# A causal convolution of four taps in gated linear attention: from twelve matmuls an image to three matmuls, a scaled copy out of PSUM and nine multiply-adds

## The chip, the cores and the metric

One core of a Trainium2 chip. The metric is the device time of one execution in microseconds (us); lower is better.

## The reference, cut to what matters

The model is gated linear attention, then an attention layer with a mixture of experts, a second attention layer, and the mixture again. Only the front of the gated linear attention matters here. Sixteen images of 256 tokens by 128 features are layer-normalised and projected to q, k and v; each goes through a causal convolution over the last four tokens, channel by channel, and a silu:

```python
def _short_conv(x, w):                      # w: one row of KS = 4 taps per channel
    xp = jnp.pad(x.transpose(0, 2, 1), ((0, 0), (0, 0), (w.shape[-1] - 1, 0)))
    y = jax.lax.conv_general_dilated(xp, w, (1,), 'VALID', ..., feature_group_count=D)
    return jax.nn.silu(y).transpose(0, 2, 1)

q = _short_conv(hidden_states @ Wq, qconv_w)
k = _short_conv(hidden_states @ Wk, kconv_w)
v = _short_conv(hidden_states @ Wv, vconv_w)
```

Then q and k are rotated by position, and four heads read a gated state in two passes (keys, a softmax, values); the result is normalised, gated, projected and added to the input.

## The kernel before

Everything up to about 551 us of the profiled execution is gated linear attention; then come the attention layers and the experts, which the change leaves alone but for two tile names. Each engine has its own instruction stream, written out by hand, and semaphores join them. Each stream runs the same `step(b, c, r)`: the second half of image `b` and the first half of the next image `c` are interleaved in it. There are 17 such steps: the first has only a first half, the last only a second half, 15 have both.

An image's tokens lie along the free dimension (T = 256) for q, k and v, with the channels in the 128 partitions. So TensorE can do the convolution with the projection: at the start VectorE multiplies the weights `g_w` by each tap (twelve products of 128x128 into `g_wc`, L1682), and `project` then accumulates, for each of q, k and v, four matmuls of the transposed image `g_xnT` shifted by 0 to 3 tokens (L500). `g_xnT` has three columns of zeros ahead of the image for this. A matmul of f32 shows as two records, so an image's convolution is 24 records of 128x256. q and k go to PSUM bank 0, v to the second half of bank 3.

In the order of a step that has both halves:

- TensorE: reads the keys of `b` (L477 to L479), turns the image `c` (L487), projects s and the gate (L495), the convolution (L500), turns the softmax product `g_pv` of `b` (`turn_p`, L465), sums (L514 to L516, they need the exponential E), values of heads 0 and 1 (L458 and L459), rotation of q and k (L520), values of heads 2 and 3, turn of v (L525), output of `b` (L542 to L544), keys of `c` (L458 and L459 with `g_qk`), output projection (L559, L563).
- ScalarE: copy of the turned E, copy of the turned image, exponential of the key scores, tanh of the gate (L437), tanh of q and k (L439), tanh of v (L441), the exponential E (L443), copy `g_pT` of the turned `g_pv` (L446), which the values wait for, copy of the turned v, copy of the output.
- VectorE: layer norm, key scores, clip, gate, softmax up to `g_pv` (L300), silu of q and k from the tanh and PSUM (`silu_qk`, L309 and L312), causal masks of the values of heads 0 and 1 (L335), silu of v (`silu_v`, L315), rotation, masks of heads 2 and 3, squares of the output (L342 to L346), masks of the keys, gate, a reciprocal (L331), residual.

`g_wc` and its neighbour `g_cw` (the taps, spread over all partitions) serve later, in the attention layers, as the fourth pair of buffers of a ring.

Of the kernel before, what the change touches and what calls it, by code (L numbers as in the profile page):

```python
# [14 lines left out]
P = 128  # L15
# [51 lines left out]
def build(nc, io):  # L67
    with ExitStack() as ctx:
        def sb(name, shape, dt=F32):
            return ctx.enter_context(nc.sbuf_tensor(name, shape, dt))  # L70
# [5 lines left out]
        def sig(name, per):  # L76
# [15 lines left out]
        g_cw = sb("g_cw", [P, 3 * KS * P])  # L92
        g_wc = sb("g_wc", [P, 3 * KS * P])
# [22 lines left out]
        a_qs.append(g_wc[:, 0:NG * T // 2].bitcast(BF16))  # L116
        a_ks.append(g_cw[:, 0:NG * T // 2].bitcast(BF16))
# [47 lines left out]
        loaded, stacked_const, constants, taps, zeroed = (ctx.enter_context(nc.semaphore(n)) for n in (  # L165
            "loaded", "stacked_const", "constants", "taps", "zeroed"))
# [13 lines left out]
            (g_w[:], io["g_w"]), (g_cw[:], io["g_cw"].to_broadcast([P, 3 * KS * P])), (g_wsg[:], io["g_wsg"]),  # L180
# [11 lines left out]
        N_LOAD, N_CONST = 16 * len(loads), 5 + 2 * len(RING)  # L192
# [3 lines left out]
            st=2, mv=2, ve=1, rstd=1, xn=2, xT=1, xnT=1, qk=1, v=1, sg=1, eqkv=2, qkv=2, eg=2,  # L196
# [58 lines left out]

        def gla_vector(dve):
# [49 lines left out]

            def silu_qk(c):
                dve.wait_ge(G["eqkv"].sem, G["eqkv"].at(c, 2))
                nc.vector.scalar_tensor_tensor(g_qkv[:, 0:2 * T], g_e[:, 0:2 * T], 1.0, ps[0][:],  # L309
                                               ALU.add, ALU.mult).then_inc(G["qkv"].sem, 1)  # L310
                dve.wait_ge(G["qkv"].sem, G["qkv"].at(c, 1))
                nc.vector.tensor_tensor(g_qk[:], g_qkv[:, 0:2 * T], cos[:], ALU.mult).then_inc(G["qc"].sem, 1)  # L312

            def silu_v(c):
                nc.vector.scalar_tensor_tensor(g_qkv[:, 2 * T:], g_e[:, 2 * T:], 1.0, ps[3][:, T:2 * T],  # L315
                                               ALU.add, ALU.mult).then_inc(G["qkv"].sem, 1)
# [47 lines left out]
            def step(b, c, r):  # L364
# [10 lines left out]
                if first:  # L375
                    silu_qk(c)
# [44 lines left out]
        def gla_scalar(act):  # L421
            def step(b, c, r):
# [10 lines left out]
                if first:  # L433
# [4 lines left out]
                    act.wait_ge(G["qk"].sem, G["qk"].at(c, 1))  # L438
                    nc.scalar.activation(g_e[:, 0:2 * T], ps[0][:], ACT.Tanh, scale=0.5).then_inc(G["eqkv"].sem, 1)  # L439
                    act.wait_ge(G["v"].sem, G["v"].at(c, 1))  # L440
                    nc.scalar.activation(g_e[:, 2 * T:], ps[3][:, T:2 * T], ACT.Tanh, scale=0.5).then_inc(G["eqkv"].sem, 1)  # L441
                    act.wait_ge(G["clip"].sem, G["clip"].at(c, TB))
                    nc.scalar.activation(g_Es[q], g_sc[:], ACT.Exp).then_inc(G["E"].sem, 1)  # L443
                if second:
                    act.wait_ge(G["tP"].sem, G["tP"].at(b, 1))
                    nc.scalar.copy(g_pT[:], ps[7][:]).then_inc(G["pT"].sem, 1)  # L446
# [9 lines left out]
        def gla_tensor(pe):  # L456
# [33 lines left out]
            def project(c):  # L490
# [7 lines left out]
                for n, out in enumerate((ps[0][:, 0:T], ps[0][:, T:2 * T], ps[3][:, T:2 * T])):  # L498
                    for s in range(KS):
                        ins = nc.tensor.matmul(out, g_wc[:, (n * KS + s) * P:(n * KS + s + 1) * P], g_xnT[:, s:s + T],  # L500
                                               start=(s == 0), stop=(s == KS - 1))
# [1150 lines left out]
        def _(pool):  # L1652
# [5 lines left out]
            nc.gpsimd.memset(g_xnT[:, 0:PAD], 0.0).then_inc(constants, 1)  # L1658
            for r in RING:
                nc.gpsimd.memset(a_va[r][:], 0.0).then_inc(constants, 1)  # L1660
            pool.wait_ge(constants, 4 + len(RING))
# [14 lines left out]
        def _(dve):  # L1676
            dve.wait_ge(loaded, N_LOAD)
            dve.wait_ge(constants, N_CONST)
            for n in range(3):
                for s in range(KS):  # L1680
                    c = (n * KS + s) * P
                    nc.vector.tensor_tensor(g_wc[:, c:c + P], g_w[:, n * P:(n + 1) * P], g_cw[:, c:c + P], ALU.mult).then_inc(taps, 1)  # L1682
# [22 lines left out]
        def _(pe):  # L1705
            pe.wait_ge(loaded, N_LOAD)
            pe.wait_ge(constants, N_CONST)
            pe.wait_ge(taps, 3 * KS)
# [104 lines left out]
```

## Time and profile before

| what | us |
|---|---|
| three runs | 2122.36, 2126.42, 2136.61 |
| their median | 2126.42 |
| the profiled execution | 2122.31 |
| its span, first to last instruction | 2120.40 |
| TensorE busy in it | 1662.1 |
| VectorE busy in it | 1136.7 |
| ScalarE busy in it | 713.2 |

A busy share is an average over stages with different limits, so the stage is read by itself. PE in the rows is TensorE, DVE VectorE, ACT ScalarE. PEclk is the share of TensorE's full clock of 2.4 GHz that was granted: 1.00 or 0.50, and something between where a stretch holds both.

### The profile page before, as it was taken

How to read it: one execution, taken by the hardware profiler on the slowest of the kernel's cores; microseconds unless marked ns; L12 is line 12 of the kernel's file. 1: busy time of each engine (PE TensorE's matmuls, PEld its weight loads, DVE VectorE, ACT ScalarE, POOL GpSimd, SP SyncE). 2: the span in 40 equal slices, each digit the busy share in tenths (PEclk: the TensorE clock that was granted, in tenths of full speed). 3: DMA queues.
4: the chain of work that ended last, by engine and by line, in shares of the span. 5: the costliest groups of instructions: out<-in, count | busy, mean ns of one | idle time of the engine just before them, and what ended most of it. 6: DMA issues, size and time to landing. Idle time of an engine off the chain costs nothing.

```text
span 2120.4 us, 39599 instructions
## 1 busy us (share of the span) xinstructions
PE 1662.1 (78%) x11828; PEld 1037.2 (49%) x11829; DVE 1136.7 (54%) x3020; ACT 713.2 (34%) x1476; POOL 576.7 (27%) x1059
## 2 busy tenths in 40 slices
PE   3888888898347777786695899999827877878498
PEld 2777777776224444443473344444313444444266
DVE  2566566656256667662343555555237666765233
ACT  0111111111025555552340344444404444555143
POOL 1001001000223444432243222222033444442234
PEclk9766776766567888885796799999957777887599
DMA  5000000000223333310225233333042333331122
GB/s 178 1 0 0 0 0 0 0 0 1 52 64 78 75 81 77 84 47 16 83 81 129 52 72 72 75 69 68 12 89 62 72 72 73 81 76 32 36 81 59
DMA packets 125168, 116.66 MB, mean 55 GB/s; under 512 B 17255, under 2 KB 107885, under 8 KB 125028
## 3 DMA queue, kind: packets, MB, share of 16 engines
q1 hardware_dynamic: 119396, 102.34, 21.0%
q0 software_dynamic: 5632, 12.63, 1.7%
q8 instruction: 66, 1.08, 0.2%
q14 instruction: 74, 0.61, 0.1%
HBM read 61.13 MB, written 53.65 MB: 54 GB/s over the span
## 4 chain that ended last, share of the span: by engine, by line
PE 67%; DVE 11%; issue 10%; POOL 6%; ACT 4%; SPq 1%; DMA 1%; POOLq 0%; DVEq 0%; ACTq 0%
PE ps L1217 5%; PE ps L1170 5%; PE ps L500 4%; PE ps L1482 4%; PE ps L1221 4%; PE ps L1496 3%; PE ps L1175 3%; PE ps L1236 3%; PE ps L1182 2%; PE ps L495 2%; PE ps L1143 2%; PE ps L1177 2%; PE ps L1250 2%; PE ps L1487 2%; PE ps L1144 1%
## 5 line engine op out<-in xcount | busy, mean ns | idle before, releaser
L1064 ACT ACTIVATE a_P<-ps 128x512 f32<-128x512 f32 (+1 forms) x384 | 215.6, 564 | 217.3 <-PE ps L1191 211.8
L703 DVE TENSOR_REDUCE a_nm<-ps 128x2 f32<-128x512 f32 x256 | 170.3, 686 | 110.9 <-PE ps L1182 107.8
L703 DVE TENSOR_REDUCE g_e<-ps 128x2 f32<-128x512 f32 x256 | 170.5, 685 | 93.7 <-PE ps L1182 92.7
L707 DVE TENSOR_REDUCE g_e<-ps 128x3 f32<-128x384 f32 x256 | 141.9, 557 | 137.0 <-PE ps L1182 132.0
L1186 PE MATMUL ps<-a_qs,a_ks 57*128 57x256 bf16 x576 | 168.7, 299 | 0.6
L1182 PE MATMUL ps<-a_ks,a_qs 54*128 54x256 bf16 x576 | 167.3, 311 | 0.0
L1175 PE MATMUL ps<-a_ks,a_qs 54*128 54x256 bf16 x384 | 112.7, 315 | 69.5 <-DVE a_nm L703 53.0
L1191 PE MATMUL ps<-a_qs,a_ks 57*128 57x256 bf16 (+1 forms) x576 | 155.4, 276 | 0.0
L888 POOL TENSOR_SCALAR a_ve<-a_mv 128x2 f32<-128x2 f32 x112 | 24.6, 220 | 340.5 <-DVE a_mv L650 339.4
L1175 PEld LDWEIGHTS ps<-a_ks,a_qs 54*128 54x128 bf16 x384 | 36.1, 97 | 160.9 <-DVE a_nm L703 69.6
L877 POOL DMA_INDIRECT row_sorted<-a_row,a_pr x64 | 65.6, 1024 | 180.8 <-DVE a_pr L635 171.0
L1064 ACT ACTIVATE g_rt<-ps 128x512 f32<-128x512 f32 (+1 forms) x96 | 53.9, 562 | 165.2 <-PE ps L1191 164.9
L1236 PE MATMUL ps<-ident,g_A 128*128 128x128 f32 x384 | 59.8, 307 | 53.5 <-ACT a_va L1046 24.3
L414 POOL TENSOR_SCALAR g_sv<-g_ss 128x8 f32<-128x8 f32 x16 | 3.1, 197 | 351.1 <-DVE g_ss L346 351.1
L1170 PE MATMUL ps<-later_k,identb 128*128 128x384 bf16 x256 | 91.5, 359 | 8.6 <-DVE g_e L707 8.5
L500 PE MATMUL ps<-g_xnT,g_wc 128*128 128x256 f32 x384 | 96.7, 413 | 0.0
L500 PEld LDWEIGHTS ps<-g_xnT,g_wc 128*128 128x128 f32 x384 | 83.3, 217 | 22.0 <-issue 9.7
L1482 PE MATMUL ps<-m_w,g_o 128*128 x160 | 87.9, 632 | 1.9 <-issue 1.2
L1170 PE MATMUL ps<-later_q,identb 128*128 128x384 bf16 x256 | 85.8, 335 | 1.0 <-ACT a_P L1064 0.8
L891 POOL TENSOR_TENSOR a_rs<-a_ve,neg_half 128x2 f32<-128x2 f32 x112 | 80.8, 722 | 20.5 <-POOL a_ve L888 20.5
L1064 ACT ACTIVATE g_qk<-ps 128x512 f32<-128x512 f32 (+1 forms) x96 | 53.8, 560 | 80.0 <-PE ps L1191 79.7
L1236 PEld LDWEIGHTS ps<-ident,g_A 128*128 128x128 f32 x384 | 47.9, 157 | 66.3 <-issue 48.7
(306 smaller groups left out, 4799.6 us busy)
## 6 DMA issues: line engine op xcount, KB each, us to landing
qk_parts<-a_pt SPq DMA_DIRECT2D x192, 96.0 KB, 2.3
qk_parts<-a_pt SPq DMA_DIRECT2D x288, 64.0 KB, 2.1
a_qs<-qk_parts SPq DMA_DIRECT2D x72, 192.0 KB, 3.7
a_ks<-qk_parts SPq DMA_DIRECT2D x72, 192.0 KB, 4.3
g_A<-row_sorted SPq DMA_DIRECT2D x40, 128.5 KB, 2.1
g_B<-row_sorted SPq DMA_DIRECT2D x40, 128.5 KB, 2.1
g_wc<-qk_parts SPq DMA_DIRECT2D x24, 192.0 KB, 3.9
g_cw<-qk_parts SPq DMA_DIRECT2D x24, 192.0 KB, 4.2
```

Source lines behind the costliest of these rows:

```text
L500: ins = nc.tensor.matmul(out, g_wc[:, (n * KS + s) * P:(n * KS + s + 1) * P], g_xnT[:, s:s + T], start=(s == 0), stop=(s == KS - 1))
L703: nc.vector.tensor_reduce(a_nms[r % 2].rearrange("p (t h) -> p t h", t=TB)[:, :, slot(h)], ps[h % 2][:].rearrange("p (t c) -> p t c", t=TB ...
L707: nc.vector.tensor_reduce(a_m3s[r % 2][:, 3 * slot(h):3 * slot(h) + 3], ps[h % 2][:, 0:CAUSAL].rearrange("p (t c) -> p t c", c=P), AXX, AL ...
L1064: nc.scalar.activation(a_P[h % NP][:, 0:W], ps[2 + h % 2][:, 0:W], ACT.Exp).then_inc(S["PT"].sem, 1)
L1170: nc.tensor.matmul(out[:, 0:CAUSAL], identb[:], later[:], start=True, stop=False)
L1175: nc.tensor.matmul(out[:, 0:T], q[:, 0:P], kk, start=True, stop=True)
L1182: nc.tensor.matmul(out[:, cols], q[:, P:T], kk, start=ffn, stop=True).then_inc(S["S"].sem, 1)
L1186: nc.tensor.matmul(out[:, 0:T], kk[:, 0:P], q, start=ffn, stop=ffn)
L1191: nc.tensor.matmul(out[:, last[0]], kk[:, P:T], last[1], start=ffn, stop=True).then_inc(S["ST"].sem, 1)
L1217: nc.tensor.matmul(bank[col:col + VA, c:c + T], va[:, 0, h, :], a_P[h % NP][:, 0:T], start=True, stop=not ffn)
L1236: ins = nc.tensor.transpose(ps[6 + t][:, quad * P:(quad + 1) * P], a_oT[:, quad * T + t * P:quad * T + (t + 1) * P], ident[:])
L1482: nc.tensor.matmul(ps[r][:], m_zT[r], m_w1[:, bass.ds(e * HID, HID)], start=True, stop=True).then_inc(M["h"].sem, 1)
```

## The change

The projection is done once for q, k and v: three matmuls (six records) instead of twelve. ScalarE copies each out of PSUM twice: as it is, into `g_pre` behind three columns of zeros, and multiplied by the last tap of each channel, into `g_conv`. VectorE then adds the three earlier taps in place, each a multiply-add of a shifted `g_pre` by one scalar per channel. The silu reads `g_conv` instead of PSUM. In ScalarE's order the two tanh of q, k and v move behind the exponential E and wait for the taps; in VectorE's order the nine multiply-adds stand between the softmax and `silu_qk`. The twelve products at the start go, and the load of the taps becomes one of 12 numbers per partition.

```diff
-        g_cw = sb("g_cw", [P, 3 * KS * P])
-        g_wc = sb("g_wc", [P, 3 * KS * P])
+        g_pre, g_conv = sb("g_pre", [P, 4 * T]), sb("g_conv", [P, 4 * T])
+        g_tap = sb("g_tap", [P, 3 * KS])
...
-            (g_w[:], io["g_w"]), (g_cw[:], io["g_cw"].to_broadcast([P, 3 * KS * P])), (g_wsg[:], io["g_wsg"]),
+            (g_w[:], io["g_w"]), (g_tap[:], io["g_tap"]), (g_wsg[:], io["g_wsg"]),
...
+        def before(n):
+
+            return g_pre[:, n * (PAD + T):(n + 1) * (PAD + T)]
...
+            def taps(c, n):
+                for s in range(KS - 1):
+                    if s == 0:
+                        dve.wait_ge(G["pre"].sem, G["pre"].at(c, n + 1))
+                        dve.wait_ge(G["tap0"].sem, G["tap0"].at(c, n + 1))
+                    else:
+                        dve.wait_ge(G["tap"].sem, G["tap"].at(c, (KS - 1) * n + s))
+                    own = g_conv[:, n * T:(n + 1) * T]
+                    nc.vector.scalar_tensor_tensor(own, before(n)[:, s:s + T], g_tap[:, n * KS + s:n * KS + s + 1], own,
+                                                   ALU.mult, ALU.add).then_inc(G["tap"].sem, 1)
+
             def silu_qk(c):
-                dve.wait_ge(G["eqkv"].sem, G["eqkv"].at(c, 2))
-                nc.vector.scalar_tensor_tensor(g_qkv[:, 0:2 * T], g_e[:, 0:2 * T], 1.0, ps[0][:],
+                dve.wait_ge(G["eqkv"].sem, G["eqkv"].at(c, 1))
+                nc.vector.scalar_tensor_tensor(g_qkv[:, 0:2 * T], g_e[:, 0:2 * T], 1.0, g_conv[:, 0:2 * T],
                                                ALU.add, ALU.mult).then_inc(G["qkv"].sem, 1)
...
             def silu_v(c):
-                nc.vector.scalar_tensor_tensor(g_qkv[:, 2 * T:], g_e[:, 2 * T:], 1.0, ps[3][:, T:2 * T],
+                dve.wait_ge(G["eqkv"].sem, G["eqkv"].at(c, 2))
+                nc.vector.scalar_tensor_tensor(g_qkv[:, 2 * T:], g_e[:, 2 * T:], 1.0, g_conv[:, 2 * T:3 * T],
                                                ALU.add, ALU.mult).then_inc(G["qkv"].sem, 1)
...
                 if first:
+                    for n in range(3):
+                        taps(c, n)
                     silu_qk(c)
...
-                    act.wait_ge(G["qk"].sem, G["qk"].at(c, 1))
-                    nc.scalar.activation(g_e[:, 0:2 * T], ps[0][:], ACT.Tanh, scale=0.5).then_inc(G["eqkv"].sem, 1)
-                    act.wait_ge(G["v"].sem, G["v"].at(c, 1))
-                    nc.scalar.activation(g_e[:, 2 * T:], ps[3][:, T:2 * T], ACT.Tanh, scale=0.5).then_inc(G["eqkv"].sem, 1)
+                    act.wait_ge(G["qkv"].sem, G["qkv"].at(c, 0))
+                    for n, made in enumerate((ps[0][:, 0:T], ps[0][:, T:2 * T], ps[3][:, T:2 * T])):
+                        act.wait_ge(G["v" if n == 2 else "qk"].sem, G["v" if n == 2 else "qk"].at(c, 1))
+                        nc.scalar.copy(before(n)[:, PAD:], made).then_inc(G["pre"].sem, 1)
+                        nc.scalar.activation(g_conv[:, n * T:(n + 1) * T], made, ACT.Identity,
+                                             scale=g_tap[:, (n + 1) * KS - 1:(n + 1) * KS]).then_inc(G["tap0"].sem, 1)
                     act.wait_ge(G["clip"].sem, G["clip"].at(c, TB))
                     nc.scalar.activation(g_Es[q], g_sc[:], ACT.Exp).then_inc(G["E"].sem, 1)
+                    act.wait_ge(G["tap"].sem, G["tap"].at(c, 2 * (KS - 1)))
+                    nc.scalar.activation(g_e[:, 0:2 * T], g_conv[:, 0:2 * T], ACT.Tanh, scale=0.5).then_inc(G["eqkv"].sem, 1)
+                    act.wait_ge(G["tap"].sem, G["tap"].at(c, 3 * (KS - 1)))
+                    nc.scalar.activation(g_e[:, 2 * T:], g_conv[:, 2 * T:3 * T], ACT.Tanh, scale=0.5).then_inc(G["eqkv"].sem, 1)
...
-                    for s in range(KS):
-                        ins = nc.tensor.matmul(out, g_wc[:, (n * KS + s) * P:(n * KS + s + 1) * P], g_xnT[:, s:s + T],
-                                               start=(s == 0), stop=(s == KS - 1))
+                    ins = nc.tensor.matmul(out, g_w[:, n * P:(n + 1) * P], g_xnT[:, PAD:], start=True, stop=True)
...
-            for n in range(3):
-                for s in range(KS):
-                    c = (n * KS + s) * P
-                    nc.vector.tensor_tensor(g_wc[:, c:c + P], g_w[:, n * P:(n + 1) * P], g_cw[:, c:c + P], ALU.mult).then_inc(taps, 1)
```

## Rows read from the trace of the kernel before

**Rows 1.** The first line of the page.
```profile
span 2120.4 us, 39599 instructions
```

**Rows 2.** Chain of waits over one middle step: start us, us, what, count.
```profile
243.57 2.90 PE ps L495 x4
246.47 5.91 PE ps L500 x24
...
255.84 1.05 PE ps L520 x2
...
275.25 0.98 PE ps L495
```

**Rows 3.** Timeline of that step: start us, us, engine, line, operation, tiles, count.
```profile
249.83 0.69 DVE L300 TENSOR_TENSOR g_pv<-g_ek,g_rz 128x512 f32<-128x512 f32 x1
...
252.20 0.60 PE L465 MATMUL ps<-ident,g_pv 128*128 128x128 f32 x4
252.40 0.38 ACT L441 ACTIVATE g_e<-ps 128x256 f32<-128x256 f32 x1 [1.13 <-PE ps L500]
...
252.68 0.62 ACT L443 ACTIVATE a_ks<-g_sc 128x512 f32<-128x512 f32 x1
...
253.20 0.58 ACT L446 COPY g_pT<-ps 128x512 f32<-128x512 f32 x1
...
253.44 0.67 PE L514 MATMUL ps<-a_ks,tri 128*128 128x256 f32 x2 [0.65 <-ACT a_ks L443]
...
254.91 0.71 PE L458 MATMUL ps<-g_pT,g_ET 64*128 64x256 f32 x4
...
255.86 1.02 DVE L335 TENSOR_TENSOR g_B<-ps,tri 128x384 f32<-128x384 f32 x2 [1.63 <-PE ps L459]
...
258.06 0.31 PE L542 MATMUL ps<-g_v,g_B 128*128 128x32 f32 x2
...
260.86 0.42 DVE L342 COPY g_o<-ps 128x256 f32<-128x256 f32 x1 [1.32 <-PE ps L544]
...
261.32 0.42 DVE L344 TENSOR_TENSOR g_sq<-g_o 128x256 f32<-128x256 f32 x1
```

**Rows 4.** Stretches of that step: us, busy time (xcount) by engine, then PEclk.
```profile
243.57:246.47 2.90, 2.90 (x5) 1.69 (x6) 1.04 (x2) 0.63 (x1) 0.00 (x0) 0.50 0.00 0
...
254.91:257.90 2.99, 2.99 (x20) 1.96 (x20) 1.95 (x4) 0.00 (x0) 0.00 (x0) 1.00 0.00 0
```

**Rows 5.** Stretches of the first and of the last step.
```profile
37.80:42.80 5.00, 2.61 (x10) 1.72 (x10) 3.10 (x5) 1.27 (x3) 0.00 (x0) 1.00 0.00 0
533.70:543.40 9.70, 8.93 (x40) 8.10 (x40) 2.04 (x4) 0.00 (x0) 0.00 (x0) 0.50 0.00 0
```

**Rows 6.** Timeline of the last step.
```profile
533.03 0.58 ACT L446 COPY g_pT<-ps 128x512 f32<-128x512 f32 x1 [3.62 <-PE ps L465]
...
533.75 1.23 PE L458 MATMUL ps<-g_pT,g_ET 64*128 64x256 f32 x4 [0.77 <-ACT g_pT L446]
...
535.41 1.02 DVE L335 TENSOR_TENSOR g_B<-ps,tri 128x384 f32<-128x384 f32 x2 [3.59 <-PE ps L459]
...
538.06 0.63 PE L542 MATMUL ps<-a_ks,g_B 128*128 128x32 f32 x2
...
543.42 0.42 DVE L342 COPY g_o<-ps 128x256 f32<-128x256 f32 x1 [4.64 <-PE ps L544]
```

**Rows 7.** Three VectorE lines: duration ns min/median/max, first and last start.
```profile
L315 DVE SCALAR_TENSOR_TENSOR g_qkv<-g_e,ps x16: 409/411/414, 39.6 to 509.3; 128x256 f32<-128x256 f32 x16
...
L289 DVE TENSOR_SCALAR g_sc<-ps x32: 414/420/426, 32.9 to 499.7; 128x256 f32<-128x256 f32 x32
...
L690 DVE TENSOR_SCALAR a_qk<-ps,a_colsb x16: 474/476/477, 1134.0 to 1458.6; 128x256 f32<-128x256 f32 x16
```

**Rows 8.** First 20 us (last: DMA share, GB/s); timeline of the start.
```profile
0.00:20.00 20.00, 0.00 (x0) 0.01 (x1) 0.00 (x0) 0.00 (x0) 4.59 (x17) 1.00 0.86 255
...
21.24 2.51 DVE L1682 TENSOR_TENSOR g_wc<-g_w,g_cw 128x128 f32<-128x128 f32 x12 [21.24 <-DMA region<-in_c_region_dram]
```

More of the change, by code:

```diff
@@ L115, in build @@
         a_qs, a_ks = ([sb(f"a_{n}s{r}", [P, NG * T], BF16) for r in range(3)] for n in "qk")
-        a_qs.append(g_wc[:, 0:NG * T // 2].bitcast(BF16))
-        a_ks.append(g_cw[:, 0:NG * T // 2].bitcast(BF16))
+        a_qs.append(g_pre[:, 0:NG * T // 2].bitcast(BF16))
+        a_ks.append(g_conv[:, 0:NG * T // 2].bitcast(BF16))
         a_va = [sb(f"a_va{r}", [P, TB * AH * VA]) for r in RING]
@@ L163, in build @@
         ps = [ctx.enter_context(nc.psum_tensor(f"ps{i}", [P, 512], F32)) for i in range(8)]
-        loaded, stacked_const, constants, taps, zeroed = (ctx.enter_context(nc.semaphore(n)) for n in (
-            "loaded", "stacked_const", "constants", "taps", "zeroed"))
+        loaded, stacked_const, constants, zeroed = (ctx.enter_context(nc.semaphore(n)) for n in (
+            "loaded", "stacked_const", "constants", "zeroed"))
         loaded_experts = ctx.enter_context(nc.semaphore("loaded_experts"))
@@ L191, in build @@
         loads = loads[:-2]
-        N_LOAD, N_CONST = 16 * len(loads), 5 + 2 * len(RING)
+        N_LOAD, N_CONST = 16 * len(loads), 7 + 2 * len(RING)
         G = {n: sig("g_" + n, p) for n, p in dict(
-            st=2, mv=2, ve=1, rstd=1, xn=2, xT=1, xnT=1, qk=1, v=1, sg=1, eqkv=2, qkv=2, eg=2,
+            pre=3, tap0=3, tap=9, st=2, mv=2, ve=1, rstd=1, xn=2, xT=1, xnT=1, qk=1, v=1, sg=1, eqkv=2, qkv=2, eg=2,
             sgt=2, rotd=1, qc=1, rs=1, qkr=1, clip=2, E=1, A=GH, Am=GH, Z=1, rz=1, ok=1, okz=1, mx=1, okm=1, ek=1,
@@ L1657, in _ @@
             nc.gpsimd.memset(blank[:, 0:2 * D], 0.0).then_inc(constants, 1)
-            nc.gpsimd.memset(g_xnT[:, 0:PAD], 0.0).then_inc(constants, 1)
+            for n in range(3):
+                nc.gpsimd.memset(before(n)[:, 0:PAD], 0.0).then_inc(constants, 1)
             for r in RING:
                 nc.gpsimd.memset(a_va[r][:], 0.0).then_inc(constants, 1)
-            pool.wait_ge(constants, 4 + len(RING))
+            pool.wait_ge(constants, 6 + len(RING))
             for r in RING:
@@ L1707, in _ @@
             pe.wait_ge(constants, N_CONST)
-            pe.wait_ge(taps, 3 * KS)
             gla_tensor(pe)
@@ L1790 @@
         "g_w": np.concatenate([spread(v[a + "Wq"]), spread(v[a + "Wk"]), v[a + "Wv"]], 1),
-        "g_cw": np.concatenate([w.reshape(1, KS * P) for w in taps], 1),
+        "g_tap": np.concatenate([w.T for w in taps], 1),
         "g_wsg": np.concatenate([v[a + "Ws"], v[a + "Wg"]], 1),
```

## The prediction, made before the changed kernel was run

> **What bounds the kernel now.** I read the page from the top, then the stage the change touches. The page gives one core and a span of 2120.4 us [rows 1], and TensorE as the busiest engine (the table above); the profiled execution's own time is 2122.31 us, so 1.9 us lie around the span, and it stands 4.11 us under the median of 2126.42 us. The gated linear attention fills the stretch from about 21 us to 551 us; the rest of the kernel runs none of the edited code, so the question is what one image costs here, sixteen times over.
>
> The chain of waits over one middle step shows that TensorE sets the end for most of it: it starts the gate projection L495 at 243.57 us, follows it with L500 (the convolution, 24 records) and reaches the next image's L495 at 275.25 us, a step of 31.68 us [rows 2]. L500 alone is 5.91 us of it. The timeline of the same step shows how tightly the other engines sit behind L500. I count from the L495 start as zero. VectorE finishes the softmax product g_pv at 6.95; TensorE, in L500 until 8.81, turns it only then (8.63 by the record starts); ScalarE does the tanh of v at 8.83, the exponential E at 9.11, the copy g_pT at 9.63 to 10.21; TensorE starts the values (L458) at 11.34; VectorE masks the first at 12.29; the output matmuls run from 14.49; VectorE copies their result at 17.29 [rows 3]. So L500 is on the path, but with little slack behind it: g_pv is ready only 1.9 us before L500 ends.
>
> The third view is the granted clock. In this step it is 0.50 (1.2 GHz) over L495 and 1.00 (2.4 GHz) over the values and the rotation; it rose in between, while TensorE was in L495 and L500 without a gap [rows 4]. The last step is the comparison that matters: it has the values and output of image 15 but no projections and no L500, and its clock is 0.50 all through [rows 5]. The same code there is much slower: copy to mask takes 1.66 us instead of 0.95, the output matmuls 5.36 us (538.06 to 543.42) instead of 2.80 us (258.06 to 260.86) [rows 3, 6].
>
> **The change, part by part.** *Removed from TensorE:* 18 of 24 L500 records, three quarters of 5.91 us, about 4.4 us a step. What is left ends by 5.8 even if all of it runs at 1.2 GHz (an estimate: L495 takes 2.90 us for four records of 384 columns, so six of 256 take 2.9 us) [rows 2].
>
> *What that releases:* nothing of turning g_pv before 6.95, because the softmax does not move. TensorE then has a hole of at least 1.1 us, turns g_pv (0.6 us), and does the sums: E no longer stands behind the tanh of v but ahead of both tanh, so it is done by about 7.4 and the sums run from 7.6 to 9.1 (1.47 us, from 253.44 to 254.91) [rows 3].
>
> *Added to ScalarE:* three copies and three scaled copies out of PSUM, 128x256 each. The nearest row is the tanh of v, 0.38 us, the next instruction starting 0.28 us after it [rows 3]; with a per-channel scale I allow 0.06 us more. That is about 1.9 us, from 5.0 to 6.9, under VectorE's softmax, so it costs nothing; without this cover the taps would start that much later.
>
> *Added to VectorE:* nine multiply-adds of 128x256, in the queue after the softmax and ahead of the silu of q and k. The trace has no such operation with a per-channel scalar. From below it is the same operation with a constant, 0.411 us; a constant replaced by one per-channel operand takes 0.476 instead of 0.420 us in another form [rows 7], so I take 0.411 + 0.056 = 0.47 us; from above, twice that addition, 0.53. Each tap waits for the one before in its chain of three; a dependent instruction starts 0.04 us after the end (260.86 + 0.42 to 261.32) [rows 3, 7]. Nine taps and six such gaps: 9 x 0.47 + 6 x 0.04 = 4.47 us, from 6.99 to 11.46.
>
> *The new wait:* ScalarE's tanh of v now waits for the ninth tap, and behind it in ScalarE's queue stands the copy g_pT, which the values on TensorE wait for. Tanh of v at 11.51, g_pT 0.28 us later at 11.79, done at 12.37, values 0.14 us after (as 533.03 + 0.58 to 533.75) at 12.51 [rows 3, 6]. Before, they start at 11.34: **1.17 us late**, although TensorE has been free since 9.1. The silu of q and k and the cosine product (0.69 us each by their 128x512 neighbour g_pv) end at about 12.9, before the first mask at 12.51 + 0.95 = 13.46, so VectorE adds no more. From there on the queues are as before: 15 steps x 1.17 = 17.6 us, if the clock stays as it is. With taps at 0.411 us it is 0.64 a step, 10 us; at 0.53 us 1.71 a step, 26 us.
>
> *The clock:* between the end of the convolution and the values TensorE now has about 2.1 us of work in some 6.6 to 7 us; before, it was busy almost without a gap up to the values. If the clock is back at 1.2 GHz when the values start, the step pays: two pairs of values, 2 x (1.66 - 0.95) = 1.4; the rotation, two records of 512 columns, 1.9 by the L495 rate at 1.2 GHz (2.90 / 4 x 512 / 384, twice) against 1.05 in the chain, 0.8; the output, 5.36 - 2.80 = 2.6; the turn of v and the first keys, small and partly beside VectorE's squares, together 0.6. Sum 5.4 us [rows 2, 3, 6], the last term an estimate. The lower end is nothing: in the first step, after L500, TensorE was busy 2.61 of 5.00 us and the clock stayed at 1.0 [rows 5]. The stretch to come is emptier than that one; ahead of the last step's values, at 0.50, TensorE had only the key reads and the turn of g_pv, less than will be left. But the values and the rotation are themselves dense and may bring the clock back before the output matmuls, which hold half the loss. I take the middle, half of 5.4 = 2.7 us a step, 40.5 us in 15 steps.
>
> The Trainium skill, "TensorE: Matmul & The Clock Gate", section "Loop structure matters more than you think", says that the loop nest decides whether matmuls stay warm, and that a wait inside it sends the next ones off cold. It speaks against this change; the trace agrees in the last step, at 0.50, and by that rule every step would pay the whole.
>
> *At the start:* the twelve products that made g_wc go, 2.51 us with the rest held behind them [rows 8]: -2.4 us. A 768 KB load becomes one of 6 KB; at the 255 GB/s of the first 20 us that is at most 3 us. But as many loads are issued as before and the last of them releases VectorE [rows 8], so I take 0.4. The first step gains nothing else: there the taps end about where L500's tanh ended.
>
> **Sum.** 2122.3 + 17.6 + 40.5 - 2.8 = 2177.6; I say **2178 us**, against a median 4.1 us above the profiled execution.
>
> **The rivals.**
> - *The clock stays* (the first step's picture): 2122.3 + 17.6 - 2.8 = 2137 us, inside 1% of before. For it: the sums still form a dense block at about 8 to 9. Against it: nothing follows them for 3 us.
> - *The clock is lost in every step* (the last step's picture): 15 x (1.17 + 5.4) - 2.8 = +96, 2218 us. Against it: values and rotation may raise it again. This is what the rule cited above from the Trainium skill would make of the change.
> - *Faster:* the 4.4 us that leave TensorE are kept. The sums then end at 9.1, and the values could start 2.2 us earlier than now: 2122.3 - 33.6 - 2.8 = 2086 us. The place is VectorE's queue between 7.0 and the tanh of v: for the values to start before 11.34 the ninth tap must end by 10.29 (1.05 us ahead, as worked out above), so 9 taps + 0.24 fit in 3.30 us, 0.34 us each; the cheapest such row is 0.411 [rows 7]. It decides only below that.
>
> **How the numbers follow.** Forecast (clock lost in some steps or for part of them, 2150 to 2208 us): 0.60. Clock kept (2125 to 2147): 0.25. Lost throughout (above 2208): 0.11. Faster than 2105: 0.04. The range reaches down into the kept clock and up to its loss nearly everywhere: 2132 to 2212. A measurement of this kernel can tell about 1% from no change, 21 us; so faster 0.04, same 0.25, slower 0.71.
>
> **What would show it.** L500 with six records a step; taps at 0.47 us, 4.5 us in all, starting as g_pv ends; ScalarE idle before the tanh of v until the last tap; TensorE idle some 3 us before the values, which start at about 12.5; granted clock 0.5 at the start of the values in many steps, with the output matmuls lasting over 5 us there; steps of two lengths, near 33 and near 38 us. Steps all near 32.9 us mean that the clock was kept; a step under 31.7 us with the values earlier than 11.3 means that the taps were mispriced. If values start late though the ninth tap ends by 10, the queue behind it was misread.

## The result, and the profile after

The changed kernel takes 2194.72 us (median of four runs, 2173.30 to 2213.76) against 2127.29 us for the kernel before on the same chips. The ratio is 1.0278, with a 95% interval of 1.0182 to 1.0374; it compares means and leaves out the run of 2213.76 us, which counts as slow. So the kernel is slower, by 1.8 to 3.7%; the forecast was 2178 us. The profiled execution took 2186.78 us, 64.5 us more than the 2122.31 us of before.

The code moved down by 22 to 24 lines: L495 is now L519, L500 is L523, L465 is L489, the values L482 and L483, the output L564 to L566, `g_pT` L470. The taps are L319, ScalarE's copies L459 and L460. First the span from the page, and then how these lines are listed one by one (duration in ns least/median/most, first and last start):

```profile
span 2184.9 us, 39474 instructions
...
L523 PE MATMUL ps<-g_xnT,g_w x96: 377/631/635, 29.2 to 547.2; 128*128 128x256 f32 x96
...
L459 ACT COPY g_pre<-ps x48: 372/374/395, 31.2 to 548.3; 128x256 f32<-128x256 f32 x48
...
L460 ACT ACTIVATE g_conv<-ps,g_tap x48: 479/498/518, 31.5 to 548.6; 128x256 f32<-128x256 f32 x48
...
L319 DVE SCALAR_TENSOR_TENSOR g_conv<-g_pre,g_tap,g_conv x144: 476/485/485, 32.1 to 553.0; 128x256 f32<-128x256 f32 x144
```

Six records an image (96 in 16), nine taps of 0.485 us. Next, the timeline of one middle step, as [rows 3] have it for the kernel before:

```profile
223.69 2.90 PE L519 MATMUL ps<-g_wsg,g_xnT 128*128 128x384 f32 x4 [0.65 <-ACT g_xnT L447]
...
226.38 1.84 PE L523 MATMUL ps<-g_xnT,g_w 128*128 128x256 f32 x6
...
229.38 0.52 ACT L460 ACTIVATE g_conv<-ps,g_tap 128x256 f32<-128x256 f32 x1
...
229.92 0.69 DVE L304 TENSOR_TENSOR g_pv<-g_ek,a_ks 128x512 f32<-128x512 f32 x1
230.53 4.39 DVE L319 SCALAR_TENSOR_TENSOR g_conv<-g_pre,g_tap,g_conv 128x256 f32<-128x256 f32 x9
...
230.67 1.12 PE L489 MATMUL ps<-ident,g_pv 128*128 128x128 f32 x4 [2.45 <-DVE g_pv L304]
...
231.58 1.06 PE L536 MATMUL ps<-g_E,tri 128*128 128x256 f32 x2
...
233.29 0.94 PE L538 MATMUL ps<-g_E,tri 128*128 128x256 f32 x2
233.52 0.63 ACT L465 ACTIVATE g_e<-g_conv 128x512 f32<-128x512 f32 x1 [3.10 <-DVE g_conv L319]
...
234.96 0.42 ACT L467 ACTIVATE g_e<-g_conv 128x256 f32<-128x256 f32 x1 [0.81 <-DVE g_conv L319]
235.28 0.57 ACT L470 COPY g_pT<-ps 128x512 f32<-128x512 f32 x1
...
236.00 0.71 PE L482 MATMUL ps<-g_pT,g_ET 64*128 64x256 f32 x4 [1.77 <-ACT g_pT L470]
...
236.85 1.59 PE L542 MATMUL ps<-g_qkv,rot 128*128 128x512 f32 x2
```

Counted from L519 as zero: the convolution is over by 4.6, TensorE waits 2.45 us for `g_pv`, the taps end at 11.23, and behind them in ScalarE's queue come the tanh of v and `g_pT`, which the values wait for. The values start at 12.31. From the taps to the values this is the chain that the prediction drew.

The granted clock is the other half. The stretches below (us; busy time and count of PE, PEld, DVE, ACT, POOL; PEclk; the last two are DMA) cover values to output, first in this step, then in a step that starts at 437.04 us:

```profile
236.00:240.45 4.45, 4.45 (x21) 2.72 (x21) 3.38 (x7) 0.00 (x0) 0.00 (x0) 0.65 0.00 0
240.45:243.41 2.96, 2.96 (x27) 2.92 (x26) 0.63 (x2) 0.37 (x1) 0.00 (x0) 0.94 0.00 0
449.35:455.01 5.66, 5.66 (x20) 3.44 (x21) 3.38 (x7) 0.00 (x0) 0.00 (x0) 0.50 0.00 0
455.01:460.21 5.20, 5.20 (x27) 5.14 (x26) 0.63 (x2) 0.37 (x1) 0.00 (x0) 0.50 0.00 0
```

In the first the clock is low over part of the values and the rotation and up again for the output, 2.96 us. In the second it is 0.50 through both, the output takes 5.20 us, and TensorE had stood idle for 3.37 us ahead of these values. Eight steps are 34.0 to 34.1 us long and three 37.5, the others 33.8 to 36.2; the kernel before has 31.0 to 32.5. Over the 14 steps from the second L519 to the sixteenth the mean is 35.01 us against 31.59. On the mean of these steps the values start at 12.31 us against 11.35, so they are 0.96 us late; the other 2.46 us are lost behind their start (22.70 us from there to the next L519, against 20.24).

The gated linear attention ends at 599.8 us instead of 550.8: +49.0 us. The other 15.5 us lie in code that the change doesn't touch, 14.2 of them in the three attention stages. Their stretches, before and after:

```profile
571.20:917.30 346.10, 248.49 (x2172) 131.96 (x2172) 226.97 (x680) 160.01 (x328) 148.34 (x299) 0.81 0.34 78
1143.80:1472.90 329.10, 298.88 (x2577) 144.38 (x2576) 174.89 (x448) 124.94 (x272) 78.69 (x144) 0.89 0.34 74
1550.50:1908.40 357.90, 261.93 (x2168) 139.04 (x2168) 226.26 (x679) 159.37 (x327) 148.00 (x299) 0.76 0.33 75
```

```profile
619.60:973.30 353.70, 254.17 (x2176) 135.99 (x2180) 226.82 (x680) 159.95 (x328) 148.32 (x299) 0.78 0.35 76
1201.90:1539.30 337.40, 302.75 (x2576) 145.39 (x2574) 174.81 (x448) 125.06 (x272) 78.70 (x144) 0.88 0.34 72
1616.90:1973.10 356.20, 258.20 (x2168) 137.77 (x2168) 225.55 (x680) 159.52 (x327) 148.13 (x299) 0.76 0.34 76
```

The counts nearly agree and VectorE, ScalarE and GpSimd are busy within 1 us of before; the first two stages are longer at a lower clock, the third is not.

### The profile page after: what moved, and what is told of

Same layout as the page of the kernel before. It is cut to its first block, busy times and chain, and to the rows that moved or that the text cites. A ratio compares the mean times of both kernels' runs of the same rounds, so it can differ in the third digit from the quotient of the medians.

```text
span 2184.9 us, 39474 instructions
## 1 busy us (share of the span) xinstructions
PE 1658.8 (76%) x11540; PEld 1017.2 (47%) x11541; DVE 1199.5 (55%) x3152; ACT 746.5 (34%) x1572; POOL 576.9 (26%) x1061
## 4 chain that ended last, share of the span: by engine, by line
PE 61%; DVE 14%; issue 10%; POOL 5%; ACT 4%; SPq 2%; DMA 1%; DVEq 0%; POOLq 0%; ACTq 0%
PE ps L1239 5%; PE ps L1192 5%; PE ps L1243 4%; PE ps L1504 3%; PE ps L1518 3%; PE ps L1197 3%; PE ps L1258 3%; DVE g_conv L319 3%; PE ps L1204 2%; PE ps L1165 2%; PE ps L519 2%; PE ps L1272 2%; PE ps L1199 2%; PE ps L482 2%; PE ps L1509 2%
## 5 line engine op out<-in xcount | busy, mean ns | idle before, releaser
L921 POOL CAST a_pt<-a_qk 128x512 bf16<-128x512 f32 x48 | 29.3, 610 | 178.2 <-ACT a_qk L1064 92.8
L1239 PE MATMUL ps<-g_sc,a_va 128*32 128x256 f32 x192 | 74.0, 474 | 2.9 <-ACT g_pv L1086 2.9
```

The costliest lines, as they stand in the source:

```text
L1239: nc.tensor.matmul(bank[col:col + VA, c:c + T], va[:, 0, h, :], a_P[h % NP][:, 0:T], start=True, stop=not ffn)
```

## The experiments

What each kernel is stands further down. Every ratio is against runs of the kernel before on the same chip. "Mean step" is over the same 14 steps of each profile; "end" is the end of the gated linear attention.

| kernel | time, us | ratio to before (95%) | mean step | end |
|---|---|---|---|---|
| before | 2126.62 | 1 | 31.59 | 550.8 |
| changed | 2194.72 | 1.0278 (1.0182 to 1.0374) | 35.01 | 599.8 |
| one_tap | 2110.03 | 0.9943 (0.9906 to 0.9979) | 30.72 | 537.9 |
| no_taps | 2117.31 | 0.9960 (0.9938 to 0.9983) | 30.79 | 536.6 |
| no_taps_spare | 2103.28 | 0.9900 (0.9874 to 0.9925) | 30.67 | 534.2 |
| spare_after_conv | 2161.27 | 1.0168 (1.0137 to 1.0200) | 34.01 | 584.7 |
| spare_both | 2155.88 | 1.0127 (1.0085 to 1.0168) | 33.28 | 573.4 |
| six_taps | 2132.85 | 1.0016 (0.9988 to 1.0043) | 31.73 | 548.7 |
| p_first | 2152.55 | 1.0116 (1.0075 to 1.0158) | 32.42 | 565.5 |
| p_first_v_late | 2171.97 | 1.0229 (1.0165 to 1.0292) | 34.25 | 589.8 |
| e_first | 2112.63 | 0.9949 (0.9918 to 0.9980) | 30.65 | 536.9 |

**The matmuls taken out, nothing put in (one_tap).**

```diff
-                    for s in range(KS):
-                        ins = nc.tensor.matmul(out, g_wc[...], g_xnT[:, s:s + T], start=(s == 0), stop=(s == KS - 1))
+                    s = KS - 1
+                    ins = nc.tensor.matmul(out, g_wc[...], g_xnT[:, s:s + T], start=True, stop=True)
```

> The kernel before with the three earlier taps' matmuls left out: six records a step at the convolution instead of 24, and nothing put in their place, neither on VectorE nor on ScalarE. Three of the four taps are missing from what it computes. Theory (clock): TensorE is idle or thin for so long behind the six records that the granted clock falls to 0.5 ahead of the sums, values and output, and most of what the 18 records took comes back there: 2110 to 2155 us, no gain over about 2127. Rival (the clock plays no part, the change costs only its taps' chain): 18 records of about 0.24 us less in each of 15 steps, 4.4 us x 15 = 65 us: about 2062 us, with steps near 27.5 us. Where the time of the unedited attention and MoE stages moves as well, by ten us or so, that is the clock's pattern there and not this edit.

Measured: 2110.03 us, at the lower edge of the first theory and far from the rival's 2062. Taking 18 records away, worth 5.91 x 3/4 = 4.4 us by [rows 2], shortens a step by 0.87 us. Its timeline says why:

```profile
207.75 2.90 PE L495 MATMUL ps<-g_wsg,g_xnT 128*128 128x384 f32 x4 [0.68 <-ACT g_xnT L429]
210.44 1.75 PE L500 MATMUL ps<-g_xnT,g_wc 128*128 128x256 f32 x6
213.99 0.69 DVE L300 TENSOR_TENSOR g_pv<-g_ek,a_ks 128x512 f32<-128x512 f32 x1
...
214.74 1.12 PE L465 MATMUL ps<-ident,g_pv 128*128 128x128 f32 x4 [2.54 <-DVE g_pv L300]
215.65 1.06 PE L514 MATMUL ps<-g_E,tri 128*128 128x256 f32 x2
...
217.35 0.85 PE L516 MATMUL ps<-g_E,tri 128*128 128x256 f32 x2
218.13 0.71 PE L458 MATMUL ps<-g_pT,g_ET 64*128 64x256 f32 x4
```

The kernel leaves three of the four taps out of the convolution. TensorE waits 2.54 us for `g_pv`, then turns it and does the sums at half rate (1.12 and 1.06 us against 0.60 and 0.67 in [rows 3]). The turn starts at 6.99 instead of 8.63, 1.64 us earlier and not 4.4, and from there to the values it takes 3.39 us instead of 2.71: they start at 10.38 instead of 11.34. Most of the 4.4 us was never to be had; VectorE's softmax takes the larger part of it and the low clock the rest.

**The taps taken out, with and without useless matmuls (no_taps, no_taps_spare).**

```diff
-                    for n in range(3):
-                        taps(c, n)
...
-                    act.wait_ge(G["tap"].sem, G["tap"].at(c, 2 * (KS - 1)))
+                    act.wait_ge(G["tap0"].sem, G["tap0"].at(c, 2))
...
-                    act.wait_ge(G["tap"].sem, G["tap"].at(c, 3 * (KS - 1)))
+                    act.wait_ge(G["tap0"].sem, G["tap0"].at(c, 3))
```

and, for the second, behind the projection of v (the half bank that they write is read by nobody):

```diff
+                for n in range(9):
+                    nc.tensor.matmul(ps[6][:, T:2 * T], g_w[:, n % 3 * P:(n % 3 + 1) * P], g_xnT[:, PAD:], start=True, stop=True)
```

> The changed kernel without VectorE's nine multiply-adds a step: only the last tap, scaled by ScalarE in the copy, is left of the convolution, and the tanh wait for that copy. Three of the four taps are missing from what it computes. Rival (chain of the taps): with the taps' chain gone the values start as early as before and the 18 records are saved: 2065 to 2100 us. Theory (clock): the chain is only some 1 us of a step, so 15 to 25 us of the changed kernel's loss go with it, and the clock's part stays: 2130 to 2175 us, no faster than the kernel before.

> Both edits: no multiply-adds on VectorE (three of four taps missing from what it computes) and 18 useless matmul records behind the projection of v. Theory (clock): the clock stays up through the sums and values as before, and the values do not wait for taps: 2095 to 2135 us, faster than without the useless records by some 30 us. Rival (no clock): the useless records give back the time that the convolution saved, so it is slower than without them, by up to 4 us x 15 = 60 us, and no faster than the kernel before.

Measured: 2117.31 and 2103.28 us. The first misses both theories (2130 to 2175, and 2065 to 2100). The nine taps are worth 599.8 - 536.6 = 63 us, not 15 to 25. The second is inside the clock theory's range and 14 us under the first, not 30. But of the 26.1 us between their two profiled executions (2122.39 and 2096.31) only 2.4 lie in the gated linear attention; the three attention stages, which neither edit touches, make 16.9 of the rest (1043.4 and 1026.5 us). So the total is no evidence for the clock theory; the step is: 18 more records in it, and it is no longer but shorter by 0.12 us (30.67 against 30.79). The values start at 10.39 with them and at 10.23 without (starts of L480 in the same two timelines, 214.07 - 203.68 and 215.67 - 205.44): the records lie in the wait for `g_pv` (2.18 us in no_taps), and what they delay comes back as clock, in the sums (0.60 us each line against 1.06). Without them the values start anywhere from 9.9 to 10.5 in 14 steps of nearly one length (30.7 to 30.9 us, the last 30.5).

**Useless matmuls in the changed kernel (spare_after_conv, spare_both).** The first adds the nine matmuls (18 records) shown above. The second adds to that, between the sums and the values:

```diff
                 if first:
                     sums(c, q)
+                    if second:
+                        for n in range(5):
+                            nc.tensor.matmul(ps[6][:, T:2 * T], g_w[:, 0:P], g_xnT[:, PAD:], start=True, stop=True)
```

> The changed kernel with 18 more matmul records in each step, right behind the projection of v, into a half of a PSUM bank that nobody reads: useless work that keeps TensorE at it where the old convolution did. Theory (clock): the loss of the change is mostly the clock behind an idle TensorE, so useless work brings part of it back: steps near 34 us or under instead of 34 to 37.5, total 2140 to 2175 us, under the changed kernel's 2195. Rival (the loss is the chain of the taps alone, the clock plays no part): the records lie in TensorE's idle time ahead of the values and change nothing, about 2190 us, or they delay the turn and the sums and it is slower, up to 2230 us.

> The changed kernel with useless matmul records in both of TensorE's empty places of a step: 18 behind the projection of v (as in the run before) and 10 more between the sums and the values, 28 in all. The values cannot start before the taps, the tanh of v and the copy of g_pT, at 12.3 us, whatever TensorE does. Theory (the empty time ahead of the values costs the clock behind it): with both places filled the clock holds at 1.0 from the values on, the time from the start of the values to the end of the step falls from 21.7 to about 20.3 us as in the kernel before, steps near 32.6 us: 2130 to 2155 us. Rival (the wait for the taps alone is what the change lost): steps stay at 34 us or grow by what the records are in the way: 2160 to 2200 us.

Measured: 2161.27 us, in the range of the clock theory, and 2155.88, 0.9 us above it and under the rival's 2160. Work that nobody needs makes the changed kernel faster, the end of its gated linear attention by 15.1 and by 26.4 us. Two views of spare_both show how: the timeline of the step from 285.28 us, and the stretches before and behind the start of its values.

```profile
285.28 2.90 PE L519 MATMUL ps<-g_wsg,g_xnT 128*128 128x384 f32 x4 [0.65 <-ACT g_xnT L447]
...
295.02 2.32 PE L604 MATMUL ps<-g_xnT,g_w 128*128 128x256 f32 x10
...
296.88 0.57 ACT L470 COPY g_pT<-ps 128x512 f32<-128x512 f32 x1
...
297.59 0.71 PE L482 MATMUL ps<-g_pT,g_ET 64*128 64x256 f32 x4 [0.24 <-ACT g_pT L470]
...
317.81 0.98 PE L519 MATMUL ps<-g_wsg,g_xnT 128*128 128x384 f32 x1 [0.65 <-ACT g_xnT L447]
```

```profile
285.28:297.59 12.31, 12.06 (x49) 9.41 (x49) 9.53 (x21) 5.14 (x13) 0.00 (x0) 0.88 0.00 0
297.59:303.30 5.71, 5.71 (x44) 4.71 (x44) 3.83 (x8) 0.37 (x1) 0.00 (x0) 1.00 0.00 0
```

The values start at 12.31, as in the changed kernel, since the taps haven't moved. But TensorE has no gap, the clock is 1.00 through values and output, and the step is 32.53 us long. This splits the loss of the changed kernel's mean step: 32.53 - 31.59 = 0.94 us are the values' late start, 35.01 - 32.53 = 2.48 us are the clock, close to the 0.96 and 2.46 read from the start of the values above. Three of the 14 steps are as clean as this one; in most steps of this run the clock rose later and the ten records were in the way (steps up to 33.9 us, values at 13.28 in the step from 217.82), so its mean holds both. In spare_after_conv TensorE still idles 2.44 us ahead of the values, the rotation takes 2.07 us, and its steps stay near 34.1; what went are the steps of 37.5.

**A shorter chain of taps (six_taps).**

```diff
-                for s in range(KS - 1):
-                    if s == 0:
+                for s in range(1, KS - 1):
+                    if s == 1:
```

with the counts of the waits to match.

> The changed kernel with six of VectorE's nine multiply-adds a step (the first tap of each channel is missing from what it computes). The taps' chain is 3 x 0.48 = 1.45 us shorter, so that the values could start near 10.9 us, against 12.3 with nine and 10.2 with none. Theory A (the step grows by what the values are late): about 0.7 us a step over the kernel without taps, steps near 31.5 us, 2120 to 2135 us. Theory B (the step and the clock's rises and falls lock to each other, so that steps come in a few lengths, 30.7 or 34.1 us, with nothing between): either as without taps, 2105 to 2122 us, or as with nine, 2155 to 2185 us.

Measured: 2132.85 us, in theory A's range, with steps from 30.8 to 32.6 us and one of 34.4. Theory B's two lengths, 30.7 or 34.1 with nothing between, did not come. But theory A's reason does not hold either: the values start at 10.74 to 10.76 us in all 14 steps but the last, and the steps still differ. In the step from 208.84 us TensorE waits 1.81 us ahead of the values, the rotation takes 1.99 us and the step 32.49; in the next it waits 0.38 us, the rotation takes 1.13 and the step 31.08. The first three taps removed give 35.01 - 31.73 = 3.28 us of a step, the other six 0.94: the values start at 10.74 in the step from 208.84 us, and most of six taps lies beside TensorE's own turn and sums.

**The queue on ScalarE (p_first, p_first_v_late).** The wait for the turned `g_pv` and the copy `g_pT`, now in a helper `copy_p`, go ahead of the two tanh; nothing else moves:

```diff
                     nc.scalar.activation(g_Es[q], g_sc[:], ACT.Exp).then_inc(G["E"].sem, 1)
+                    if second:
+                        copy_p(b)
                     act.wait_ge(G["tap"].sem, G["tap"].at(c, 2 * (KS - 1)))
```

and in the second kernel VectorE's order changes too:

```diff
-                    for n in range(3):
+                    for n in range(2):
                         taps(c, n)
                     silu_qk(c)
                 if second:
                     for h in range(2):
                         mask_values(b, h)
                 if first:
+                    taps(c, 2)
                     silu_v(c)
```

> The changed kernel with ScalarE's copy of g_pT ahead of its two tanh instead of behind them: the values read g_pT and not the taps, and stand behind the taps only by ScalarE's order. Nothing is left out of what is computed. Theory (the values' wait is a place in ScalarE's queue, and the loss of clock follows from it): values at 10.3 to 10.6 us of a step instead of 12.3, the taps' end shows only at the rotation (near 12.0 us instead of 13.2), steps of 30.7 to 32 us: 2115 to 2150 us. Rival (the nine taps take VectorE's time, 4.4 us a step, and that is what counts): the rotation and all behind it wait as before, steps stay near 34 us: 2165 to 2200 us.

> The changed kernel with the copy of g_pT ahead of the two tanh, and on VectorE the three multiply-adds of v behind the first two masks of the values instead of ahead of the silu of q and k. Nothing is left out. Theory (what is left of the loss with the copy moved is the rotation's wait for taps that it does not read): the rotation at 11.0 us of a step instead of 11.9, steps of 31 to 32 us, 2130 to 2150 us against 2152. Rival (VectorE has to do these 1.5 us anyway, now ahead of the turn of v, the rotation's product and the later masks): those come later by as much, no gain or a loss: 2150 to 2180 us.

Measured: 2152.55 us, and 2171.97 with both. One place in a queue is worth 599.8 - 565.5 = 34 us of the 49; p_first's 2152.55 lies 2.55 us above the theory's range, its steps (31.6 to 32.9 us) at and above the theory's. Its timeline shows values and rotation:

```profile
224.26 0.58 ACT L442 COPY g_pT<-ps 128x512 f32<-128x512 f32 x1 [1.50 <-PE ps L494]
...
226.50 0.71 PE L487 MATMUL ps<-g_pT,g_ET 64*128 64x256 f32 x4
...
228.02 1.13 PE L547 MATMUL ps<-g_qkv,rot 128*128 128x512 f32 x2 [0.59 <-DVE g_qkv L324]
```

The values are at 10.37 of the step from 216.13 us (in every second step at 8.9), with no wait but the sums; the rotation is at 11.89, now behind the taps. With the taps of v put later the rotation does come at 11.36, yet the turn of v waits 1.43 us for the silu of v and comes at 15.25 instead of 14.40, and the step is 33.8 us. VectorE has to do the 1.5 us somewhere: that was the rival.

**The kernel before with one line moved (e_first).**

```diff
+                    act.wait_ge(G["clip"].sem, G["clip"].at(c, TB))
+                    nc.scalar.activation(g_Es[q], g_sc[:], ACT.Exp).then_inc(G["E"].sem, 1)
...
                     nc.scalar.activation(g_e[:, 2 * T:], ps[3][:, T:2 * T], ACT.Tanh, scale=0.5).then_inc(G["eqkv"].sem, 1)
-                    act.wait_ge(G["clip"].sem, G["clip"].at(c, TB))
-                    nc.scalar.activation(g_Es[q], g_sc[:], ACT.Exp).then_inc(G["E"].sem, 1)
```

> The kernel before with one edit on ScalarE: the exponential E is taken ahead of the two tanh of the convolution instead of behind them. Nothing is left out. In the kernel before the sums wait for E, which stands behind the tanh that wait for the convolution: TensorE stands still for 0.65 us ahead of the sums in the step from 211.08 us. Theory (that stall is on the path of the step): 0.65 us x 15 = 10 us less, to 18 us with a little clock kept: 2105 to 2120 us. Rival (g_pT comes behind the tanh anyway and holds the values as late as before): within 5 us of the kernel before.

Measured: 2112.63 us, ratio 0.9949 (0.9918 to 0.9980). With all 24 records in place the step is 30.65 us, as short as with 18 of them removed (30.72). It beats both kernels, the one before by half a per cent. The changed kernel has this move in it already, so against e_first its gated linear attention loses 599.8 - 536.9 = 63 us, as much as the nine taps are worth in no_taps. The timeline shows the sums right behind the turn, without the 0.65 us of [rows 3]:

```profile
209.46 6.04 PE L500 MATMUL ps<-g_xnT,g_wc 128*128 128x256 f32 x24
...
211.05 0.63 ACT L439 ACTIVATE g_E<-g_sc 128x512 f32<-128x512 f32 x1 [0.82 <-DVE g_sc L289]
...
215.34 0.60 PE L465 MATMUL ps<-ident,g_pv 128*128 128x128 f32 x4
...
215.77 0.60 PE L514 MATMUL ps<-g_E,tri 128*128 128x256 f32 x2
...
217.16 0.71 PE L458 MATMUL ps<-g_pT,g_ET 64*128 64x256 f32 x4
```

**The unedited stages (before_again, after_again, after_wide).** Two second profiles, and the changed kernel with its new buffers as wide as those they replaced:

```diff
-        g_pre, g_conv = sb("g_pre", [P, 4 * T]), sb("g_conv", [P, 4 * T])
+        g_pre, g_conv = sb("g_pre", [P, 3 * KS * P]), sb("g_conv", [P, 3 * KS * P])
```

> The kernel before, unchanged, for a second profile. The attention and MoE stages behind the gated linear attention are the same code in both kernels, and in their profiles the three attention stages together took 1033 us before and 1047 us after. Theory (this time hangs on the clock's pattern in one execution, not on the edit): the three stages differ from the first profile's 346.1, 329.1 and 357.9 us by several us, their sum by 5 to 15 us. Rival (the edit moved buffers, and that costs the attention some 14 us): the three stages repeat within 2 us each, their sum near 1033 us.

> The changed kernel, unchanged, for a second profile, beside that of the kernel before. Theory (the clock's pattern in one execution): the three attention stages differ from the first profile's 353.7, 337.4 and 356.2 us by several us, and their sum may fall to that of the kernel before, 1033 us. Rival (the moved buffers): they repeat within 2 us each, their sum near 1047 us. In the gated linear attention steps of 34.0 us and some of 37.5 us again; how many of the long ones there are sets the spread of the changed kernel's times, 2173 to 2214 us.

> The changed kernel with the two new buffers made as wide as the two that they replaced (1536 columns instead of 1024), so that every later buffer stands where it stood in the kernel before, but for the 12 columns of the taps. The gated linear attention is the same. It asks what the 9 to 15 us are that the three attention stages take more in the changed kernel's two profiles (1047.3 and 1047.9 us) than in those of the kernel before (1033.1 and 1039.0 us). Theory (the state of the clock when the stage begins, which the step before it leaves): nothing comes back, the sum stays at 1040 to 1052 us. Rival (the place of the buffers): the sum falls to 1033 to 1039 us.

Measured, one execution each: 2134.25, 2186.13 and 2228.34 us. The gated linear attention repeats for the kernel before (550.8 and 552.0 us, mean step 31.59 both times). In the changed kernel it ends at nearly the same time (599.8 and 601.4 us), but after_again shows another picture of the clock. In its step from 305.57 us, 34.0 us long, the sums run at full rate, from 7.48 to 8.93, and the values behind the gap at half:

```profile
313.05 0.60 PE L536 MATMUL ps<-g_E,tri 128*128 128x256 f32 x2
...
317.88 1.23 PE L482 MATMUL ps<-g_pT,g_ET 64*128 64x256 f32 x4 [3.37 <-ACT g_pT L470]
...
319.46 1.98 PE L542 MATMUL ps<-g_qkv,rot 128*128 128x512 f32 x2
...
321.38 0.71 PE L482 MATMUL ps<-g_pT,g_ET 64*128 64x256 f32 x4
```

All 14 steps of after_again begin the values at 0.50, as six of the 14 in the first profile do; in the other eight there the sums run at half rate or little above it, and the values begin at 1.00. The three attention stages, in us, with their sum:

| profile | first | second | third | sum |
|---|---|---|---|---|
| before | 346.1 | 329.1 | 357.9 | 1033.1 |
| before_again | 352.3 | 329.0 | 357.7 | 1039.0 |
| changed | 353.7 | 337.4 | 356.2 | 1047.3 |
| after_again | 357.0 | 337.9 | 353.0 | 1047.9 |
| after_wide | 358.6 | 335.1 | 359.5 | 1053.2 |
| no_taps_spare | 346.7 | 329.0 | 350.8 | 1026.5 |
| one_tap | 345.6 | 335.5 | 355.6 | 1036.7 |

Neither pair of theories holds for all stages. The first stage of the same kernel differs by 6.2 us between two executions, so part of the 15.5 us is no effect of the edit. But the second stage repeats, 329 us in the kernel before and 337 us in the changed one, and the sum of the changed kernel's three stages repeats too. The place of the buffers does not explain it: with after_wide the sum is 1053.2, 1.2 us above what the clock theory allowed, and no_taps_spare, with the changed kernel's buffers, has the shortest sum of all. Nor does a second stage of 329 us belong to the kernel before: one_tap, with that kernel's buffers, takes 335.5 us, and no_taps_spare takes 329.0. What sets it at 329 or 337 us stays open, and with it how much of the 15.5 us the edit causes.

## Why the prediction was right, and where it was not

**What held.** The kernel is slower by late values and lost clock, as forecast; 2194.72 us were measured for 2178. By the steps:

- *L523 with six records, over by 5.8:* six, over by 4.6. *`g_pv` at 6.95, not moved:* 6.92. *Taps 0.47 us, from 6.99 to 11.46:* 0.485, from 6.84 to 11.23, with hardly a gap between them.
- *Six copies of ScalarE, 1.9 us, hidden:* 2.02 us (227.88 to 229.90), hidden under the softmax. The copy with a per-channel scale was undersized: 0.498 against 0.374 us without, 0.124 us more where 0.06 was allowed. The Trainium skill, "ScalarE: Activation LUTs", section "What ACT_TABLE_LOAD costs", puts each per-partition operand at about 93 ns. By the same section of the Trainium skill an ACTIVATE with one such operand takes 280 ns + 0.833 ns a column, an estimate of 493 ns for 256 columns; the 498 ns of the trace agree. The 124 ns are a difference to another instruction, the plain copy.
- *Values at 12.51, 1.17 us late in each step:* 12.31; the clean step of spare_both puts the lateness at 0.94 us, 14.1 us in 15 steps where 17.6 were forecast. p_first shows that the wait is the place of `g_pT` in ScalarE's queue, as the prediction had it.
- *Half of the 5.4 us of clock, 2.7 a step:* 2.48, 37.2 us in 15 steps for 40.5. This agreement is luck in part: the half was picked as the middle, and how many steps are long sets the mean, three of 14 here and all 14 in after_wide. Of the two extremes the upper was near: the 37.5-us steps lose 37.5 - 32.53 = 5.0 us. The lower, nothing, came in no step: the others lose 34.05 - 32.53 = 1.5.
- *The start, -2.8:* the first norm begins at 20.77 us, and the gate projection L519 at 26.51 where L495 was at 29.41: -2.9 (in before_again L495 was at 30.47, so this start moves by 1 us without the edit). *The first step, nothing:* +1.4 (25.70 us from its projection to the next, against 24.31). It is the step for which [rows 5] had shown the clock up; in the changed kernel it fell at 39.4 us, as these two stretches show:

```profile
34.50:39.40 4.90, 2.46 (x9) 1.01 (x7) 4.50 (x10) 1.42 (x3) 0.00 (x0) 1.00 0.00 0
39.40:44.40 5.00, 3.89 (x17) 3.07 (x18) 2.00 (x5) 0.00 (x0) 0.00 (x0) 0.50 0.00 0
```

The terms add to 14.1 + 37.2 + 1.4 - 2.9 = 49.8 us; the gated linear attention ends 49.0 us later.

**What failed.** *The sentence that the rest of the kernel runs none of the edited code* led to a term of nothing for it. It took 15.5 us more, 14.2 of them in the attention, for a cause that stays open. In the gated linear attention the forecast was too high, 55.3 us for 49.0. The two errors partly cancel (49.0 + 15.5 = 64.5), so that 2178 lies within 9 us of the profiled 2186.78 is in part luck. *The rival "faster"* took the clock as kept from the sums, which "run from 7.6 to 9.1", into the values. In all of after_again the sums did run like that, but with the values at half rate behind them; in the step shown of the first profile the sums ran at half rate, from 7.89 to 10.53. In no step of the three profiles with all nine taps (changed, after_again, after_wide) do both run at full rate. So this rival was priced too well: it put the kernel without the taps' cost at 2086 us, with the values 2.2 us earlier; no_taps took 2117.31, with the values at 9.9 to 10.5 us instead of 9.1.

**The signs.** The clock at the start of the values was named as 0.5 "in many steps", and it is, in six of 14 steps and in all 14 of after_again. But the output lasting over 5 us does not follow from it: in after_again's 34.0-us step above the clock is back at 1.00 for the second pair of values (0.71 us) and the output. In the step of the first profile shown in the result the fall came under the rotation instead (1.59 us against 1.13 in p_first). The two lengths are 34.0 and 37.5 us, for some 33 and 38; what parts them is the clock of the output, 2.96 us at 0.94 or 5.20 us at 0.50. The steps near 33 us that were forecast for a kept clock came in no profile of the changed kernel: the shortest full step is 33.8. The rule that the prediction cites from the Trainium skill, "TensorE: Matmul & The Clock Gate", section "Loop structure matters more than you think", is drawn there for a long wait on a DMA. Taken for any wait, it made every step pay the whole; the 14 steps of after_wide do (37.3 to 37.6 us), the first profile's do in three of 14.

## What to carry to other kernels

Before taking matmuls out of TensorE, look at what the next matmul waits for: here the softmax product was ready only 1.9 us before the convolution ended, so 4.4 us of TensorE time were worth 0.87 us a step, and moving one ScalarE line gave as much. When a new wait goes into an in-order queue, move everything that doesn't need the awaited data ahead of it; `g_pT` behind the taps was 34 of 49 us. A wait just ahead of dense matmuls costs twice, what they start late and then the clock: 0.94 and 2.48 us a step here.

## What the runs showed of the hardware

- Useless matmuls can pay: 28 more records a step brought the changed kernel from a ratio of 1.0278 to 1.0127.
- One wait can bring the clock down. In spare_after_conv TensorE works without a gap up to the 2.44 us that it waits for the values' data, and the rotation behind them takes 2.07 us; in spare_both's step above, where 10 records fill all but 0.24 us of that wait, it takes 1.13.
- One and the same gated linear attention ran at different step lengths from one execution to the next: three steps of 37.5 us late in the loop in the first profile, four at its beginning in after_again (mean 35.07 us), all 14 in after_wide, whose stage ends at 636.1 us instead of 599.8. Whether its wider buffers play a part in that was not tried a second time. The Trainium skill, "TensorE: Matmul & The Clock Gate", section "What's actually happening", says that the same kernel can have a different number of slow matmuls in each execution, and puts the penalty of this ramp under 1% of a typical span. Here the ends of the first profile and of after_wide are 36.3 us apart, 1.7% of the span of 2184.9 us, since the state returns in every step.
